# The end of an attention and experts layer: the order of the last statistics on the vector engine and of the last products among the sums on TensorE

**Profiler page.** The page is one execution under the profiler, slowest core; times in us unless marked ns, Lnnn a source line. Parts: engine busy times, 40 slices in busy tenths (PEclk is TensorE's granted clock), DMA queues, the critical chain, the costliest instruction groups (busy, mean ns, idle before and its releaser), DMA issues. The chain is left out here.

```text
span 128.5 us, 2801 instructions
## 1 busy us (share of the span) xinstructions
PE 112.9 (88%) x851; PEld 86.9 (68%) x855; DVE 97.8 (76%) x476; ACT 61.7 (48%) x170; POOL 59.4 (46%) x82
## 2 busy tenths in 40 slices
PE   6998999999999998999898899999998699899300
PEld 2438785686987775787764647876785699799300
DVE  4797698896699999989899876789443696178872
ACT  2187368567279943334452424536453100864551
POOL 2273244565996500000000777778777780007670
PEclk9999999999999999999999999999999999999985
DMA  4990000000089370000002685265111100990044
GB/s 116 354 332 9 0 0 0 5 0 3 0 286 360 151 218 3 5 0 0 8 0 48 193 234 159 52 148 73 52 61 48 48 8 15 304 316 26 0 163 163
DMA packets 9895, 12.73 MB, mean 99 GB/s; under 512 B 1549, under 2 KB 7311, under 8 KB 9875
## 3 DMA queue, kind: packets, MB, share of 16 engines
q1 hardware_dynamic: 6962, 7.02, 17.3%
q0 software_dynamic: 1504, 3.71, 10.4%
q10 hardware_dynamic: 1408, 1.77, 3.8%
HBM read 7.60 MB, written 5.05 MB: 98 GB/s over the span
## 5 line engine op out<-in xcount | busy, mean ns | idle before, releaser
L472 POOL TENSOR_TENSOR rstd<-var,half 128x4 f32<-128x4 f32 x16 | 17.8, 1113 | 28.2 <-DVE var L755 19.6
L526 POOL DMA_INDIRECT xg<-htab,tok x13 | 13.6, 1043 | 29.0 <-DVE tok L1070 25.2
L656 ACT ACTIVATE gu<-bank 128x256 f32<-128x256 f32 x32 | 13.8, 442 | 18.8 <-PE bank L1254 18.8
L1249 PE MATMUL bank<-hT,w1s 128*128 128x256 f32 x64 | 20.2, 397 | 0.0
L1254 PE MATMUL bank<-hT,w3s 128*128 128x256 f32 x64 | 19.7, 390 | 0.0
L1176 PE MATMUL bank<-idle 128*128 128x512 bf16 x62 | 16.7, 412 | 1.4 <-DVE idle L761 1.3
L1290 PE MATMUL bank<-w2m,gu 128*128 128x128 f32 x128 | 15.1, 276 | 1.4 <-issue 1.4
L551 POOL DMA_INDIRECT ytab<-ye,dst x13 | 14.2, 1095 | 4.0 <-issue 3.0
L1290 PEld LDWEIGHTS bank<-w2m,gu 128*128 128x128 f32 x128 | 14.6, 192 | 1.8 <-issue 1.8
L657 ACT ACTIVATE upc<-bank 128x256 f32<-128x256 f32 x32 | 13.7, 444 | 0.0
L1176 PEld LDWEIGHTS bank<-idle 128*128 128x128 bf16 x66 | 6.7, 104 | 8.5 <-issue 3.6
(11 more groups left out here) (178 smaller groups left out, 216.6 us busy)
## 6 DMA issues: line engine op xcount, KB each, us to landing
ytab<-zeros POOLq DMA_DIRECT2D x8, 256.0 KB, 3.8
htab<-h SPq DMA_DIRECT2D x4, 264.0 KB, 2.8
y<-ytab SPq DMA_DIRECT2D x4, 256.0 KB, 5.3
y<-ytab ACTq DMA_DIRECT2D x4, 256.0 KB, 6.0
out<-x_in SPq DMA_DIRECT2D x3, 256.0 KB, 2.2
cst<-in_constants SPq DMA_DIRECT2D x1, 661.5 KB, 5.8
w1e<-in_L_ffn_ew SPq DMA_DIRECT2D x5, 128.0 KB, 2.4
w3e<-in_L_ffn_ew SPq DMA_DIRECT2D x5, 128.0 KB, 2.6
```

The costliest lines, as they stand in the source:

```text
L472: g_.tensor_tensor(rstd[k][:, q], var[k][:, q], half[:], ALU.pow).then_inc(s_r[k], 1)
L526: g_.indirect_dma_start(out=xg[:, place, :], out_offset=None, in_=htab[:, :], in_offset=bass.IndirectOffsetOnAxis(ap=rows_at, axis=0), bou ...
L656: s_.activation(gu[:, at, half_], bank[UP_BANK[u]][:, 0:256], ACT.Silu)
L1249: t_.matmul(bank[UP_BANK[u]][:, 0:256], w1s[:, k // HB, 128 * (k % HB):128 * (k % HB) + 128], hT[:, at:at + 256], start=True, stop=True)
```

**Starting point.**

| what | value |
|---|---|
| time, median of 3 runs | 130.18 us (130.16 to 130.21) |
| profiled execution, its own time | 130.31 us |
| its span in the profile | 128.5 us |
| TensorE busy | 112.9 us (88%) |
| vector engine busy | 97.8 us (76%) |
| ScalarE busy | 61.7 us (48%) |
| GpSimd busy | 59.4 us (46%) |
| mean granted clock of TensorE | 0.984 |

**Task.**

```python
def reference(x, gate_w, gate_b, ew1, ew3, ew2, sw1, sw3, sw2):   # x: 4 x 512 x 128, float32
    x = x + _layernorm(dilated_attention(_layernorm(x)))          # segments of 64, dilation 4
    return x + _layernorm(ffn(_layernorm(x), ...))

def ffn(x, ...):                          # 2048 tokens, 16 experts, top 2, capacity 320
    # each expert: the tokens that chose it, y = swiglu(xs, w1, w3, w2) * its logit
    out = zeros.at[idxs].add(ys)          # at most two rows y for each token
    shared = vmap(lambda w1, w3, w2: swiglu(flat, w1, w3, w2))(sw1, sw3, sw2)   # 2 shared experts
    return out + shared.mean(0)
```

**Modification.** The vector engine takes the statistics of the fourth group ahead of the residuals of the first and the second. TensorE takes the first quarter of the fourth group's down products ahead of the first sums of y, two quarters between the first and the second sums, and one between the second and the third; before it was none, two and two.

```diff
-            end_stats(2), residual(0), end_stats(3), residual(1)
-
-            residual(2)
+            end_stats(2), end_stats(3), residual(0), residual(1), residual(2)
...
             downs(0), downs(1), downs(2)
+            down_part(3, 0)
             sums(0)
-            down_part(3, 0), down_part(3, 1)
+            down_part(3, 1), down_part(3, 2)
             sums(1)
-            down_part(3, 2), down_part(3, 3)
+            down_part(3, 3)
             sums(2), sums(3)
```

**Forecast.** The prediction took the end as a chain over five engines: sums on TensorE, statistics, power and shift on GpSimd, norm, residual, store. Gains of 0.55 + 0.37, about 0.9 us, gave 129.25 us, range 128.95 to 129.75.

**Outcome.** The edit saved 0.62% of the run time.

The changed kernel took 129.44 us, median of 4 runs (129.36 to 129.55); the kernel before, run beside it, 130.19 us (4 runs). The ratio is 0.9938, 95% interval 0.9921 to 0.9955: faster by 0.75 us. The forecast was 129.25 us, range 128.95 to 129.75. The profiled execution took 129.55 us, with a span of 127.8 us (128.5 before).

What follows compares the result with a forecast made beforehand.

Steps and rivals of the forecast that it cites:

- The power, forecast 0.37 us: Third group's power on GpSimd: beside statistics instead of a residual it takes 1.01 us, not 1.38; 0.37 us comes back.
- TensorE's order, forecast 0.55 us: One quarter fills TensorE's 0.74 us idle before the first sums; third group's statistics start 0.5 to 0.6 us earlier.
- The sum: The end of the kernel: 0.55 + 0.37, about 0.9 us gained in all.
- The strongest way to slower, 130.6 us: Third shift held through the second residual until about 123.0; norm 0.45 us later than before; chance of slower 0.07.

**Why the prediction was right on the time, and which term was too large.**

The changed kernel took 129.44 us against 130.19 (ratio 0.9938, 0.9921 to 0.9955). The change does two things at the end. The third group's power on GpSimd is no longer held by a residual on the vector engine, which is worth 0.38 us in the changed kernel's trace. And the third group's statistics no longer wait for TensorE, which is worth 0.59 us, less what comes back as later second statistics when y lands early: 0.58 us in the changed kernel's trace, nothing where the loads were held back. Measured from the first addition of y, the change is thus worth 0.39 us in the one and 0.98 in the other, and the measured 0.75 lies between them. Each trace gives the three distances that show it (A: start of the first addition of y to the start of the second group's statistics; B: from there to the third group's; C: from there to the issue of the last store):

| kernel | A us | B us | C us | sum |
|---|---|---|---|---|
| before | 4.62 | 2.68 | 7.12 | 14.42 |
| changed | 5.20 | 2.09 | 6.74 | 14.03 |
| only the vector engine's order changed | 4.62 | 2.68 | 6.74 | 14.04 |
| only TensorE's order changed | 5.07 | 2.09 | 7.11 | 14.27 |
| the latter, with a one-input sum in the first residual's place | 4.62 | 2.09 | 6.72 | 13.43 |
| changed, but quarters one, one and two | 4.70 | 2.38 | 6.74 | 13.82 |
| before, loads of y held back | 4.72 | 2.58 | 7.11 | 14.41 |
| changed, loads of y held back | 4.62 | 2.09 | 6.73 | 13.44 |

The rows of the kernel before from which its distances are taken, with its addition of the fourth group's y (118.02):

```profile
111.90 0.69 DVE L1148 TENSOR_TENSOR y<-y 128x512 f32<-128x512 f32 x1 [3.75 <-DMA y<-ytab]
...
116.52 0.89 DVE L747 BATCH_NORM_STATS2 bn<-bank 128x6 f32<-128x128 f32 x4 [0.17 <-PE bank L1444]
...
118.02 0.68 DVE L1148 TENSOR_TENSOR y<-y 128x512 f32<-128x512 f32 x1
...
119.20 0.89 DVE L747 BATCH_NORM_STATS2 bn<-bank 128x6 f32<-128x128 f32 x4 [0.50 <-PE bank L1444]
...
126.32 0.34 ACTq L415 DMA_DIRECT2D out<-x_in  x1
```

**The power, forecast 0.37 us: right.** The prediction read one row, a power that started 0.17 us into a residual and took 1.38 us instead of 1.01, as GpSimd being held while the vector engine adds two tiles in SBUF. C falls by 0.38 to 0.40 us in every kernel in which no addition runs beside the third group's power, and only in those. With the vector engine's order of before kept (TensorE's as in the change) and the first residual replaced by a sum with one input (a `tensor_reduce`), busy for the same 0.68 us at the same place, the power took 1.01 us and C was 6.72: it is the addition of two tiles, not the time on the vector engine. That sum also writes 32 values to a row where the residual writes 512, and no run separates this from the second input. All seven powers that started under an addition in the traces of the kernel before and of the changed one end 0.87 to 0.91 us after the end of that addition (the third group's in the kernel before: residual from 120.69 to 121.37, power's end 122.24). The Trainium skill, "SBUF — State Buffer", section "Who interferes with whom", says that a vector instruction with two SBUF inputs contends with a GpSimd instruction that reads SBUF, and that a `tensor_reduce` on trn2 never does; with both rules these traces agree (1.38 and 1.01 us).

**TensorE's order, forecast 0.55 us: the mechanism was right, the size was not.** The step was that the quarter put ahead of the first sums is free, since TensorE had sat idle there for 0.74 us, and that the fourth group's addition of y doesn't move. The third statistics do follow the second after 2.09 us instead of 2.68, in every kernel with the change's order on TensorE. But the gap of 0.74 us was that of one execution. It is the time that TensorE, done with the down products, waits for the addition of y, and it was 0.28 us with only the vector order changed and 0.49 with the orders of before and the loads held back; in the changed kernel's own trace it would have been about nil (the down products without the quarter end near 112.24, that is 113.13 less 0.89, and the first addition at 112.23). There the quarter pushed the second statistics back from 4.62 to 5.20 us after the start of the first addition, and the fourth addition went from 118.02 to 118.23, though y had landed 0.36 us earlier. With only TensorE's order changed, the down products would have ended near 112.58 and the addition ended at 112.70: 0.13 us more room than in the changed kernel, and 0.13 us less push-back (5.07). By these two traces an execution with the room that the prediction read, 0.68 us between the same two ends, would have lost nothing (an estimate). Putting one quarter less ahead of the second sums brought them to 4.70; loads late enough that TensorE waits behind the quarter too brought them to 4.62. So by the trace TensorE's order is worth between 0.01 us (changed kernel) and 0.59 us (changed, loads held back), by how late y lands.

**The sum.** The last store was issued at 125.57 us instead of 126.32: 0.36 us from an earlier landing of y in that execution, 0.58 back in A, 0.59 in B, 0.38 in C, which gives 0.75. The forecast, 0.93 us, had no term for A. The landing is not the change's doing, as both programs are the same ahead of it: from the issue of the last scatter to the work that waits for it went 3.40 us in the kernel before and 2.62 in the changed one, and over all eight traces 3.33 or 3.40 in two and 2.62 or 2.63 in six. In both groups there are kernels with TensorE's old order and with a new one.

The landing and A hang together, however. In the changed kernel's trace TensorE had no gap up to the end of the second sums, so y could have landed 0.36 us later and the last store would still have been issued at 125.57, while in the trace of the kernel before the first sums wait for y and a delay of it goes through. So, as estimates, the change brings 0.39 us where y lands as early as in the changed kernel's trace (14.42 less 14.03), and 0.98 where it lands as late as with the loads held back (14.42 less 13.44). That the time came out inside the range is in part luck: with 0.39 us it would have been 129.80 us, just above the stated 129.75.

**The strongest way to slower, 130.6 us: it did not happen.** It said that the third group's shift slips behind the start of the first residual and is held through the second. The shift ran from 121.57 to 121.77, the residual began at 121.80: 0.03 us were left. The price was too high as well. The prediction allowed for the fourth group's power to be held by both early residuals; it was held by the first alone and ended at 123.35, 0.87 us after that residual's end. And the fourth group's shift, which started 0.01 us into the third residual, took 0.74 us. By these rows a late third shift would have ended near 122.55 and not at 123.0, and the norm would have started about when it did in the kernel before (an estimate).

**What stays open.** How the landing of y is spread over the executions that were only timed, and with it how the 0.75 us divide. In a noisier session each half alone had a ratio whose interval holds 1 (0.9982, 0.9949 to 1.0015, with the vector engine's order, and 0.9986, 0.9957 to 1.0015, with TensorE's), and with the loads held back the changed kernel was faster by 0.66 us in the medians, not by the 0.97 of the two traces. The split rests on the traces, one execution of each kernel.

**What to carry to other kernels.**

A wait in a profile that ends on a DMA is that of one execution: before work is put into such a gap, ask what ends ahead of it, what lands behind it, and what the new work delays when the transfer comes early. Look at what the vector engine runs beside each short GpSimd instruction on the critical path: a GpSimd row that is longer than its fellows of the same form, and ends at a steady distance behind the end of an addition of two tiles (0.87 to 0.91 us for the power here), has been held; statistics or a reduction in that place cost it nothing here (1.01 us). To compare kernels whose runs are noisier than the change, measure distances from the same event inside each trace.

**What the runs showed of the hardware that was not expected.**

A held GpSimd instruction gets in between two additions that follow each other without a gap: in the changed kernel, with two residuals from 121.80 to 123.08, the power that started at 121.97 took 1.38 us, and not the 1.98 of a hold through both (123.08 + 0.87 - 121.97).

The hold goes one way in these rows. The second of those residuals was not slowed by the power that had then begun; the two took 1.28 us together. With the loads held back and the orders of before, a power of the first group started ahead of an addition of y, and neither was held (1.05 and 0.69 us):

```profile
115.64 1.05 POOL L473 TENSOR_TENSOR rstd<-var,half 128x4 f32<-128x4 f32 x1 [10.26 <-DVE var L760]
115.79 0.69 DVE L1153 TENSOR_TENSOR y<-y 128x512 f32<-128x512 f32 x1 [0.24 <-DMA y<-ytab]
```

The Trainium skill, "SBUF — State Buffer", section "SBUF: two separate sides", says that whichever of the two starts first gets the shared port pair for its whole instruction. These rows differ from that for a power of 128x4 values: the addition that came 0.15 us behind it was not blocked for the 0.9 us that the power still took.
